# A decoder layer: cross attention with one exponential per half tile, and the work from the last attention pass to the end reordered

## The diff under test

In cross attention the bias of the exponential becomes a subtraction on VectorE that reads the scores in PSUM and writes them to SBUF; one exponential over 616 elements then works in place. The score banks are released by the subtraction instead of the exponentials. A transpose waits for the normalisation of its own half tile, and a normalisation for the transposes that read its own half. The router weight is transposed before the loop, through psE. The calls on every engine from the last pair on are in another order; ranking of the first half uses psE; the low halves of the shared expert of chunks 0 and 1 go from GpSimd to VectorE; row loads of the blocks wait for the shared hidden product of chunk 0 and no longer for its output; at the end, combining and the shared expert of chunks 2 and 3 are interleaved.

```diff
             def exps(p, t, f):
-                n = 2 * t + f
-                act.wait_ge(xs_max, nth(8, p, n))
-                if t > 0 or not first_pair(p):
-                    act.wait_ge(xs_norm, nth(8, p, n - 2))
-                for h in range(HT):
-                    last = a.activation(c_exp[:, f, h, :], psS[:, 2 * f + h // HB, (h % HB) * KEYS:(h % HB) * KEYS + KEYS],
-                                        ACT.Exp, bias=c_neg_max[:, f, h:h + 1])
-                last.then_inc(xs_exp, 1)
+                act.wait_ge(xs_sub, nth(8, p, 2 * t + f))
+                a.activation(c_exp[:, f, :, :], c_exp[:, f, :, :], ACT.Exp).then_inc(xs_exp, 1)
...
             def shift(p, t, f):
...
                 d.reduce_max(c_neg_max[:, f, :].rearrange("p (j h) -> p j h", j=2), s, AX, negate=True).then_inc(xs_max, 1)
+                if t > 0 or not first_pair(p):
+                    dve.wait_ge(xs_norm, nth(8, p, n - 2))
+                else:
+                    dve.wait_ge(v_lo_c, B // 2)
+                dve.wait_ge(xs_max, nth(8, p, n))
+                for j in range(2):
+                    h = slice(HB * j, HB * j + HB)
+                    last = d.tensor_tensor(c_exp[:, f, h, :], s[:, j, :, :],
+                                           rep(c_neg_max[:, f, h], 2, [P, HB, KEYS]), ALU.add)
+                last.then_inc(xs_sub, 1)
...
             def normalise(p, t, f):
                 pool.wait_ge(xs_inv, nth(8, p, 2 * t + f))
-                if f == 0 and (t > 0 or not first_pair(p)):
-                    pool.wait_ge(et_done, 12 * p + 3 * t)
+                if t > 0 or not first_pair(p):
+                    pool.wait_ge(et_done, 12 * p + 3 * t - 1 + f)
...
             def scores(p, t, f):
-                    pe.wait_ge(xs_exp, nth(8, p, 2 * t + f - 2))
+                    pe.wait_ge(xs_sub, nth(8, p, 2 * t + f - 2))
...
             def transpose_probs(p, t, n):
-                if n == 0:
-                    pe.wait_ge(xs_norm, nth(8, p, 2 * t + 1))
+                if n < 2:
+                    pe.wait_ge(xs_norm, nth(8, p, 2 * t + n))
```

The order on TensorE from the last pair on, and in the setup (the other engines' lists follow it):

```diff
             queries(0, 1)
+            transpose_router_weight()
...
             transpose_probs(LAST, 0, 2)
-            transpose_router_weight()
             scores(LAST, 2, 1)
-            pe.wait_ge(r_wT_lo, 1)
+            transpose_probs(LAST, 1, 0)
+            transpose_probs(LAST, 1, 1)
+            transpose_probs(LAST, 1, 2)
+            scores(LAST, 3, 0)
+            attend(LAST, 0, 0)
+            attend(LAST, 0, 1)
+            scores(LAST, 3, 1)
+            pe.wait_ge(q_evac, 2 * PAIRS)
             transpose_x3(0, 0)
             transpose_x3(0, 1)
...
             transpose_probs(LAST, 3, 2)
-            rank(0)
             attend(LAST, 1, 0)
             attend(LAST, 1, 1)
             shared_hidden(0, 0)
             project(LAST, 1)
             shared_hidden(0, 1)
             pe.wait_ge(xo_added, 2 * PAIRS)
-            shared_hidden(0, 2)
             transpose_x3(2, 0)
             transpose_x3(2, 1)
-            shared_hidden(0, 3)
+            rank(0)
+            shared_hidden(0, 2)
             router(2)
-            shared_out(0)
             transpose_x3(3, 0)
             transpose_x3(3, 1)
+            shared_hidden(0, 3)
+            router(3)
             shared_hidden(1, 0)
-            router(3)
+            shared_out(0)
             shared_hidden(1, 1)
+            rank(1)
+            experts = {0: experts_of(0), 1: experts_of(1)}
             shared_hidden(1, 2)
             shared_hidden(1, 3)
-            rank(1)
             shared_out(1)
...
-            for c in (2, 3):
-                for u in range(FT):
-                    shared_hidden(c, u)
-                shared_out(c)
+            for u in range(FT):
+                shared_hidden(2, u)
+            shared_hidden(3, 0)
+            shared_out(2)
+            for u in range(1, FT):
+                shared_hidden(3, u)
+            shared_out(3)
```

GpSimd's list behind the last pair, and the load of the rows:

```diff
+            rstd_of(OWN_STATS + 3)
             pool.wait_ge(zeroed, 16 * HALVES)
-            send_rows(0)
-            shared_lo(0, 0)
-            send_rows(1)
-            shared_lo(0, 1)
...
-            for t in range(HNT, NT):
+            for t in range(NT):
                 send_rows(t)
...
-            sp.wait_ge(y_done, 4)
+            sp.wait_ge(sh_done, FT)
             for j in range(ROWS_IN + 2):
                 load_block(j)
```

More of the change, by code:

```diff
@@ L253, in build @@
         kb_loaded, vb_loaded = ([sem(f"{w}b_loaded{b}") for b in range(2)] for w in "kv")
-        xs_done, xs_max, xs_exp, xs_sum, xs_inv, xs_norm = (
-            sem(n) for n in ("xs_done", "xs_max", "xs_exp", "xs_sum", "xs_inv", "xs_norm"))
+        xs_done, xs_max, xs_sub, xs_exp, xs_sum, xs_inv, xs_norm = (
+            sem(n) for n in ("xs_done", "xs_max", "xs_sub", "xs_exp", "xs_sum", "xs_inv", "xs_norm"))
         et_done, et_hi, et_lo = sem("et_done"), sem("et_hi"), sem("et_lo")
@@ L515, in weights_lo @@
                 g.tensor_tensor(e_w1_lo[:, e, :, :], f32(e_w1_lo[:, e, :, :]), f32(e_w1_hi[:, e, :, :]), ALU.subtract).then_inc(ew1_lo, 1)
-            def shared_lo(c, u):
-                pool.wait_ge(sh_hi, nth(FT, c, u))
-                g.tensor_tensor(hT.lo[:, u, :], act32[:, u % 2, 1, :], f32(hT.hi[:, u, :]), ALU.subtract).then_inc(sh_lo, 1)
             def send_rows(t):
@@ L543, in _ @@
             rstd_of(OWN_STATS)
-            rstd_of(OWN_STATS + 1)
+            for e in range(0, 3):
+                weights_lo(e)
             normalise(LAST, 2, 0)
             normalise(LAST, 2, 1)
+            rstd_of(OWN_STATS + 1)
+            for e in range(3, 6):
+                weights_lo(e)
             normalise(LAST, 3, 0)
@@ L549, in _ @@
             rstd_of(OWN_STATS + 2)
-            for e in range(NE):
+            for e in range(6, NE):
                 weights_lo(e)
+            rstd_of(OWN_STATS + 3)
             pool.wait_ge(zeroed, 16 * HALVES)
-            send_rows(0)
-            shared_lo(0, 0)
-            send_rows(1)
-            shared_lo(0, 1)
[L557 to L569, removed]
-            for t in range(HNT, NT):
+            for t in range(NT):
                 send_rows(t)
@@ L667, in router_weight_hi @@
                 act.wait_ge(r_wT_done, 1)
-                copy(r_wT.hi[:, :, :], psM[:, 1, 0:DT * NE].rearrange("p (t e) -> p t e", e=NE)).then_inc(r_wT_hi, 1)
+                copy(r_wT.hi[:, :, :], psE[:, 0:DT * NE].rearrange("p (t e) -> p t e", e=NE)).then_inc(r_wT_hi, 1)
             def ffn_tokens_hi(c, f):
@@ L748, in _ @@
             queries_hi(0, 1)
+            router_weight_hi()
             act.wait_ge(v_lo_c, B // 2)
@@ L794, in _ @@
             probs_hi(LAST, 0, 2)
-            router_weight_hi()
             exps(LAST, 2, 0)
+            exps(LAST, 2, 1)
+            expert_weights_hi(0)
+            probs_hi(LAST, 1, 0)
+            expert_weights_hi(1)
+            probs_hi(LAST, 1, 1)
+            expert_weights_hi(2)
+            probs_hi(LAST, 1, 2)
+            exps(LAST, 3, 0)
+            out_hi(LAST, 0)
             for b in range(2):
@@ L799, in _ @@
             ffn_tokens_hi(0, 0)
+            exps(LAST, 3, 1)
             ffn_tokens_hi(0, 1)
-            probs_hi(LAST, 1, 0)
-            exps(LAST, 2, 1)
+            expert_weights_hi(3)
+            probs_hi(LAST, 2, 0)
+            expert_weights_hi(4)
+            probs_hi(LAST, 2, 1)
             logits_out(0)
-            probs_hi(LAST, 1, 1)
-            probs_hi(LAST, 1, 2)
-            exps(LAST, 3, 0)
+            probs_hi(LAST, 2, 2)
+            expert_weights_hi(5)
             ffn_tokens_hi(1, 0)
             ffn_tokens_hi(1, 1)
-            exps(LAST, 3, 1)
-            out_hi(LAST, 0)
+            probs_hi(LAST, 3, 0)
+            expert_weights_hi(6)
+            probs_hi(LAST, 3, 1)
             logits_out(1)
+            probs_hi(LAST, 3, 2)
             logits_exp(0)
[L813 to L825, removed]
             expert_weights_hi(7)
@@ L832, in _ @@
             shared_act(0, 1)
+            ffn_tokens_hi(2, 0)
+            ffn_tokens_hi(2, 1)
             shared_hi(0, 1)
             shared_act(0, 2)
-            ffn_tokens_hi(2, 0)
-            ffn_tokens_hi(2, 1)
+            expert_weights_hi(8)
             shared_hi(0, 2)
+            logits_out(2)
             shared_act(0, 3)
[L839 to L843, removed]
             ffn_tokens_hi(3, 0)
             ffn_tokens_hi(3, 1)
+            shared_hi(0, 3)
+            expert_weights_hi(9)
             shared_act(1, 0)
-            expert_weights_hi(11)
-            shared_hi(1, 0)
             logits_out(3)
             logits_exp(1)
+            expert_weights_hi(10)
+            shared_hi(1, 0)
+            expert_weights_hi(11)
             shared_act(1, 1)
@@ L874, in _ @@
                     block_hi(j + 1)
-            for c in (2, 3):
-                for u in range(FT):
-                    shared_act(c, u)
-                    shared_hi(c, u)
```

(158 more changed lines are left out.)

## The program it belongs to

```python
# x: (8, 256, 256), context: (8, 77, 256), 16 heads of 16
x = x + self_attention(layernorm(x))                  # causal, one head
q, k, v = split_heads(ln(x) @ Wq.T + bq), ...         # k and v from the context, 77 keys
attn = softmax(where(mask == 0, -1e9, q @ k.T / sqrt(16)))
x = x + merge_heads(attn @ v) @ Wo.T + bo
xf = layernorm(x).reshape(-1, 256)                    # 2048 tokens
shared = (silu(xf @ sw1) * (xf @ sw3)) @ sw2          # 512 hidden
s = sigmoid(xf @ router_w.T)                          # 8 experts
top2 = top_k(s + router_bias, 2); gates = s[top2] / (sum + 1e-9)
x = x + shared + sum over top2 of gates * (gelu(xf @ ew1[e]) @ ew2[e])
```

## Where the time went without the edit

| | |
|---|---|
| median of three runs | 499.2 us (498.07 to 499.92) |
| profiled execution | 499.29 us, its span 497.5 us |
| busy: TensorE / weight load / VectorE / ScalarE / GpSimd | 398.5 / 353.0 / 315.0 / 211.8 / 177.6 us |
| 150 to 190 us (loop): TensorE / VectorE / ScalarE busy | 29.64 / 28.14 / 20.11 us of 40, granted clock 1.00 |
| 260 to 280 us: TensorE busy, granted clock | 13.18 us of 20, 0.74 |
| 280 to 300 us | 15.12 us of 20, 0.75 |
| 300 to 320 us | 15.62 us of 20, 0.74 |
| 460 to 498 us | 28.30 us of 38, 0.91 |
| chain that ended last, by engine | TensorE 53%, VectorE 18%, ScalarE 9%, issue 8%, GpSimd 8% |

### One profiled run, no edit

How to read it: one execution, slowest core, us unless ns; L and a number is a source line. 1 busy time by engine, 2 the same in 40 slices (tenths; PEclk the granted TensorE clock), 3 DMA queues, 4 the chain that set the end, 5 groups by cost and what they waited for, 6 DMA issues and landing times.

```text
span 497.5 us, 8299 instructions
## 1 busy us (share of the span) xinstructions
PE 398.5 (80%) x2616; PEld 353.0 (71%) x2616; DVE 315.0 (63%) x705; ACT 211.8 (43%) x554; POOL 177.6 (36%) x160
## 2 busy tenths in 40 slices
PE   4898568788786778768577397895599999999776
PEld 3686457667676677757466296885599999998666
DVE  2758747775668666876874878366265555675652
ACT  2462334465464564366445225062144444433130
POOL 2364522235211622243321558445720005323720
PEclk9899869989999999999877688787799999999997
DMA  8910559220101010010600016101734446635321
GB/s 212 312 25 10 103 139 346 58 26 4 23 0 17 9 18 8 5 21 7 177 1 1 0 36 208 53 24 44 231 105 137 141 149 192 213 107 178 97 86 42
DMA packets 63105, 44.34 MB, mean 89 GB/s; under 512 B 30067, under 2 KB 59875, under 8 KB 63075
## 3 DMA queue, kind: packets, MB, share of 16 engines
q1 hardware_dynamic: 60003, 35.55, 25.9%
q0 software_dynamic: 3072, 8.39, 5.3%
HBM read 22.48 MB, written 20.19 MB: 86 GB/s over the span
## 4 chain that ended last, share of the span: by engine, by line
PE 53%; DVE 18%; ACT 9%; issue 8%; POOL 8%; DMA 3%; SPq 1%; DVEq 0%; POOLq 0%; ACTq 0%
PE psS L292 5%; PE psS L294 5%; PE psS L293 5%; ACT c_exp L652 4%; PE psO L292 4%; PE psO L294 3%; PE psO L293 3%; POOL c_prob L481 3%; PE psM L292 3%; PE psE L1555 3%; PE psM L294 3%; PE psM L293 2%; PE psE L292 2%; PE psE L293 2%; PE psE L294 2%
## 5 line engine op out<-in xcount | busy, mean ns | idle before, releaser
L481 POOL TENSOR_TENSOR c_prob<-c_exp,c_inv 128x616 f32<-128x616 f32 x32 | 43.0, 1371 | 130.8 <-DVE c_inv L1187 70.4
L652 ACT ACTIVATE c_exp<-psS,c_neg_max 128x77 f32<-128x77 f32 x256 | 57.6, 372 | 16.4 <-DVE c_neg_max L1180 15.3
L537 POOL DMA_INDIRECT y_back<-ys_dram,slot_i x32 | 31.5, 983 | 80.4 <-DMA ys_dram<-y_rows 63.9
L1555 PE MATMUL psE<-ident,c_prob 128*128 128x128 f32 x160 | 30.1, 308 | 30.2 <-DVE c_probT_lo L886 18.3
L886 DVE TENSOR_TENSOR c_probT_lo<-psE,c_probT_hi 128x512 fp32r<-128x512 f32 (+1 forms) x48 | 29.7, 619 | 30.5 <-ACT c_probT_hi L581 30.5
L1555 PEld LDWEIGHTS psE<-ident,c_prob 128*128 128x128 f32 x160 | 20.0, 154 | 37.2 <-DVE c_probT_lo L886 29.6
L581 ACT ACTIVATE c_probT_hi<-psE 128x512 fp32r<-128x512 f32 (+1 forms) x48 | 26.0, 542 | 41.1 <-PE psE L1555 41.1
L526 POOL DMA_INDIRECT xs_dram<-xn,slot_i x32 | 32.7, 1023 | 11.7 <-issue 8.3
L1541 PE MATMUL psS<-mask_add,ident_b 128*128 128x308 bf16 x64 | 21.5, 336 | 15.0 <-ACT c_exp L652 10.2
L1185 DVE TENSOR_REDUCE c_sum<-c_exp 128x8 f32<-128x616 f32 x32 | 25.2, 788 | 12.4 <-ACT c_exp L652 12.4
L886 DVE TENSOR_TENSOR hT_lo<-psS,hT_hi 128x512 fp32r<-128x512 f32 x24 | 16.6, 691 | 25.5 <-ACT hT_hi L581 25.5
(11 more groups left out here) (258 smaller groups left out, 1364.5 us busy)
## 6 DMA issues: line engine op xcount, KB each, us to landing
xs_dram<-xn SPq DMA_DIRECT2D x2, 3072.0 KB, 15.9
xs_rows<-xs_dram SPq DMA_DIRECT2D x24, 256.0 KB, 3.5
ys_dram<-y_rows SPq DMA_DIRECT2D x24, 256.0 KB, 2.3
e_w_lo<-in_L_ffn_ew SPq DMA_DIRECT2D x16, 256.0 KB, 4.7
x<-in_x SPq DMA_DIRECT2D x1, 1536.0 KB, 8.3
s_raw<-in_L_ffn_sw SPq DMA_DIRECT2D x3, 512.0 KB, 9.2
out_x<-x SPq DMA_DIRECT2D x3, 512.0 KB, 3.6
vb<-v_dram SPq DMA_DIRECT2D x64, 20.0 KB, 2.1
```

Of the source, the lines that this page charges most:

```text
L481: g.tensor_tensor(c_prob[:, f, 0:KEYS, :].rearrange("p k h -> p h k"), c_exp[:, f, :, :], rep(c_inv[:, f, :], 2, [P, HT, KEYS]), ALU.mult) ...
L537: g.indirect_dma_start(out=y_back[:, t % ROWS_BACK, k, :], out_offset=None, in_=ys_dram[h], in_offset=bass.IndirectOffsetOnAxis(ap=slot_i[ ...
L652: last = a.activation(c_exp[:, f, h, :], psS[:, 2 * f + h // HB, (h % HB) * KEYS:(h % HB) * KEYS + KEYS], ACT.Exp, bias=c_neg_max[:, f, h: ...
L1555: last = t_.transpose(psE[:, (g - 4 * n) * P:(g - 4 * n + 1) * P], c_prob[:, f, c * KROWS:(c + 1) * KROWS, :].rearrange("p k h -> p (k h)" ...
```

## Expected

The prediction saw no single engine as the bound where the change acts; a chain hopping between engines paces the attention loop. It summed 499.2 - 1 (loop) - 10 (230 to 345 us) - 3 (end) = 485 us, range 474 to 496.

## Timing with the edit

Faster: a run takes 2.7% less time than it did.

Four runs of the changed kernel gave a median of 487.3 us (482.6 to 490.9) against 499.6 us of the kernel before on the same chip; the ratio is 0.973, with a 95% interval of 0.965 to 0.980. A second series of four runs gave 484.7 us against 499.4 us, ratio 0.9735 (0.966 to 0.982).

What follows compares the result with a forecast made beforehand.

Steps and rivals of the forecast that it cites:

- 1 us from the loop: Attention loop: shorter links and score banks freed earlier, against 26 us of new VectorE work; only 1 us counted as gained.
- 10 from the stretch between the last attention pass and the expert blocks: Between 230 and 345 us: of 18.5 us of waits 13 counted, 3 given back for later ranking and row sends; net 10.
- 3 from the end: At the end, the next chunk's first product fills one of two waits for the low half, 3 us of 5.9.
- The first half of the mechanism: Attention loop: about 0.8 us VectorE pass and 0.65 us exponential replace 1.85 us; score banks free about 1 us earlier.
- a link shortens: Attention loop's chain between engines: replacing a half tile's eight exponentials by subtraction and one exponential saves 0.3 us per link.
- the 10.2 us of waits: TensorE's waits that the forecast set against score banks coming free about 1 us earlier in the attention loop.
- the price of VectorE's new work: Attention loop: 32 x 0.8 = 26 us of new work in front of VectorE's other duties, leaving 1 us gained.
- The waits that the forecast named: Between 230 and 345 us: router weight 3.9 us, ranking 7.4, low halves queued on GpSimd 7.2; 18.5 in all.
- The forecast's 0.75: Granted clock claimed near 0.75 from 230 to 345 us, where TensorE idles about a quarter of the time.
- The way to the other side: Loop's three passes: 19 us of subtractions delay probability low halves, ending at 505 us; slower by over 0.5%: chance 0.08.

## Afterwards

### Why the prediction came out right in the sum and wrong in its parts

The forecast was 485 us, the sum of 1 us from the loop, 10 from the stretch between the last attention pass and the expert blocks, and 3 from the end. The kernel took 487.3 us in one series and 484.7 in another. Two of the three terms missed, in opposite directions. Up to the end of the loop the two profiles of the changed kernel are 11.7 and 7.1 us shorter than the one before, in place of 1; the stretch behind the loop is 1 us longer in both, in place of 10 shorter. That the sum came out near is luck, not a right account of where the time goes.

**The main cause is the attention change, which the forecast priced at 1 us.** With the late order new and the eight exponentials and coarse waits put back, the kernel took 498.5 us, ratio 0.996 to the kernel before; with them it took 484.7, ratio 0.9735. So 11 us of the 13 by the ratios, 14 of the 15 by the medians, come with the one exponential and the finer transpose waits, given the late order; the attention change on the old order was not run. By TensorE's idle time (span less busy time) the late order alone took off 4.3 us (99.0 to 94.7) and the attention change 9.3 more (to 85.4). The first half of the mechanism was right: a subtraction (two instructions that together span 0.86 us) and an exponential of 0.72 us stand in for about 1.8 us of exponentials, and the score banks come free earlier. By these figures a link shortens by 0.2 us; the forecast said 0.3, where its own terms (1.85 less 0.8 and 0.65) give 0.4, and the 10.2 us of waits that it set beside this are those of the whole kernel, of which the two loop passes hold 3.6. The step that failed was the price of VectorE's new work. The forecast set 26 us of subtractions against the gain; but VectorE was idle 16 us of each 55 us pass, and with 5.3 us more of work a pass took 52.0 and 53.4 us, with about 8 us of VectorE still idle. With the one exponential and the coarse waits, so with the subtractions and without the finer waits, the kernel took 494.5 us against 498.5 with neither, though the intervals of the two ratios just meet. The finer waits, which the forecast did not price at all, mattered as well: TensorE had waited 7.4 us in two passes for the second half tile's normalisation before it transposed anything of the first. Putting the exponentials back alone gave 491.2 us, putting the waits back alone 494.5 us. Each part alone left the other's wait in place, 3.6 us for the exponentials or 5.4 us for the normalisation, and two passes took 110.4 and 109.3 us, against 111.8 with neither and 105.4 with both. TensorE's idle time in them was 20.3 and 19.3 us, against 22.3 with neither and 18.4 with both; the rest of the pair's gain is busy time at a higher granted clock (90.1 us with either part alone, 87.0 with both). The share of each part is therefore not settled, and neither is why the clock rose.

**The late order was priced at 10 us and gave none there.** The waits that the forecast named did go: the router weight's 3.9 us, the ranking's 7.4 (0.7 left), the low halves' 7.2 (2.8 left). But the stretch took 148.8 us after and 147.7 before, and 153.5 with the late order alone (the new order with the old attention). One reason is new waits: 8.4 us for the low halves of the router's tokens, where the copies now stand behind other work in the lists (chunk 2's behind the ranking's places on VectorE, chunk 3's behind an activation on ScalarE that waits for the product after the transposes); 4.9 us more for the probability low halves (16.1 us after and 11.2 before; 7.7 of the 16.1 are one wait in the last pair's attention); and 2.5 us of "issue", where the kernel now has TensorE's queue read the expert numbers of the first blocks between two products (the trace names no releaser for it), instead of just before the blocks, where TensorE waited 4.4 us for rows. In all, TensorE's waits fell only from 42.9 to 37.9 us. The other reason is that TensorE's matmuls took longer, at a granted clock of 0.81 and 0.82 in the two parts of the stretch against 0.82 and 0.84 before. (The forecast's 0.75 before the change holds from 260 to 320 us; from 230 to 345 us it was 0.79.) The shared expert's hidden matmuls of the first two chunks, before and after:

```profile
L292 PE MATMUL psS<-xf_hi,s_w_lo 128*128 128x512 f32 x32 | 13.4, 420 | 0.0
L294 PE MATMUL psS<-xf_hi,s_w_hi 128*128 128x512 f32 x32 | 13.3, 417 | 0.0
L293 PE MATMUL psS<-xf_lo,s_w_hi 128*128 128x512 f32 x32 | 13.3, 415 | 0.0
```
```profile
L292 PE MATMUL psS<-xf_hi,s_w_lo 128*128 128x512 f32 x32 | 15.4, 480 | 2.5 <-issue 2.5
L294 PE MATMUL psS<-xf_hi,s_w_hi 128*128 128x512 f32 x32 | 14.5, 454 | 0.0
L293 PE MATMUL psS<-xf_lo,s_w_hi 128*128 128x512 f32 x32 | 14.5, 454 | 0.0
```

The same 96 matmuls took 44.4 us in place of 40.0. The router's 96 took 30.5 in place of 24.2, and 48 of the shared expert's output went the other way, 15.4 in place of 20.2. TensorE's busy time in the whole stretch rose by 5.9 us, which eats the 5.0 us of waits saved. Whether the new order brought the lower clock was not tested.

**The end was priced at 3 us, and its wait gave that.** The first product of chunk 3 fills one of two waits for the low half, 5.9 us before and 2.9 after; with the old order of the end put back the waits were 5.9 us again and the kernel took 488.7 us, 4.0 and 1.4 us above the two series of the changed kernel, which is within the scatter of the runs.

**The way to the other side** was 19 us of subtractions in front of the low halves that TensorE waits for, and a time of 505 us. In the loop this did not happen: over two passes that wait was 5.7 us before and 6.7 after. A long wait came in the last pair's attention, behind the loop: 7.7 us. Most of it is the late order's and not the subtractions': with the eight exponentials and the coarse waits put back, it was already 5.6 us. Taking the router's normalisation and the next statistics out of VectorE's way cut it to 5.2 us, and the kernel still took 488.2 us.

### What to carry to other kernels

Price new work on an engine by what it finds idle in one pass of the loop, not by its sum: here VectorE took 5.3 us more in a pass where it had been idle 16 of 55 us, and the pass still got shorter. When a change has two parts, test each alone and both together: here each alone took 7 and 4 us off the kernel with neither, both took 14, and part of the difference was the granted clock and not waits. And do not add up the waits that a new order removes without asking what each engine's list puts next in the same place: here 15 of 18.5 us of named waits went, and the stretch took 1 us longer.

### What the runs showed of the hardware

The granted clock can decide more than a reordering of some microseconds. In the last pair's attention of the changed kernel TensorE had no matmul from 232 to 236 us, the granted clock in that stretch was 0.62 and in the next one 0.50, half of full speed (1.2 of 2.4 GHz); it was 1.00 again from 244 us on, after matmuls had run without a gap. The Trainium skill, "TensorE: Matmul & The Clock Gate", section "What's actually happening", says that the throttled clock is the default and that activity lifts it; the trace agrees. Two kernels with the same code from the shared expert to the blocks took 68.7 and 64.0 us there, at 0.80 and 0.87 of the clock. Differences below 5 us between single profiles of this kernel can be that.

One exponential over 616 elements took 0.717 us, and eight over 77 elements with a bias per head 1.8 us of busy time. The Trainium skill, "ScalarE: Activation LUTs", section "What ACT_TABLE_LOAD costs", gives 186 ns + 0.833 ns per element without a pointer operand and 280 ns + 0.833 ns with one, with 93 ns of overlap between neighbours: an estimate by it is 0.70 us for the one and 2.1 us for the eight. The first agrees within 3%; for the eight the trace's busy time is shorter, and the measurement decides.
